# Gram matmuls mixed in among other matmuls, and one tile's turned groups placed by ScalarE

**Profiler page.** One profiled execution on the slowest core, in us unless ns is written; L12 is line 12 of the kernel. 1 busy time (PEld: TensorE's weight loads), 2 busy tenths in 40 slices (PEclk: granted clock), 3 DMA queues, 4 the chain that ended last, 5 costly groups with the idle time before them and its releaser, 6 DMA issues.

```text
span 408.5 us, 12635 instructions
## 1 busy us (share of the span) xinstructions
PE 332.2 (81%) x5412; PEld 261.6 (64%) x5412; DVE 250.4 (61%) x406; ACT 158.4 (39%) x285; POOL 263.9 (65%) x283
## 2 busy tenths in 40 slices
PE   0386668659789998899799998979699989938977
PEld 0264446447568676678578776867477867737876
DVE  1798989905967486558948494738937691230220
ACT  2233353225415262436233453346042435272433
POOL 5777777775744777777766777777747777770010
PEclk9999998968999999999999999999999999986989
DMA  5576565531531244233442253224422353320000
GB/s 138 173 188 178 180 187 131 126 94 55 146 75 51 81 104 111 78 81 83 119 99 64 69 131 97 76 71 122 103 67 78 85 126 80 85 66 17 19 21 3
DMA packets 34062, 39.42 MB, mean 96 GB/s; under 512 B 9526, under 2 KB 28043, under 8 KB 34009
## 3 DMA queue, kind: packets, MB, share of 16 engines
q0 software_dynamic: 8800, 17.89, 17.0%
q10 hardware_dynamic: 15638, 11.02, 11.3%
q1 hardware_dynamic: 9571, 9.72, 8.0%
HBM read 35.50 MB, written 0.01 MB: 87 GB/s over the span
## 4 chain that ended last, share of the span: by engine, by line
PE 51%; DVE 30%; issue 9%; DMA 4%; ACT 4%; SPq 2%; DVEq 0%
DVE onehot L463 25%; PE mlp_ps L399 14%; PE gram_ps L365 12%; PE looked_ps L339 11%; PE mlp_ps L411 7%; PE turned L351 5%; DMA ids_wide<-ids_looked 4%; DVE parts L481 2%; DVE embT L223 2%; ACT gram L213 2%; PE mlp_ps L419 2%; ACT embT L554 2%; SPq L277 1%; DMA z<-gram 0%; ACT h L600 0%
## 5 line engine op out<-in xcount | busy, mean ns | idle before, releaser
L309 POOL DMA_INDIRECT rows<-tbl,ids_now x272 | 260.2, 957 | 104.1 <-issue 73.5
L463 DVE TENSOR_SCALAR onehot<-ids_wide,row_number 128x513 fp32r<-128x513 int32 x288 | 193.3, 736 | 15.2 <-DMA ids_wide<-ids_looked 15.2
L339 PE MATMUL looked_ps<-onehot,parts 125*128 125x512 f32 x576 | 158.2, 419 | 47.1 <-DVE parts L481 27.4
L339 PEld LDWEIGHTS looked_ps<-onehot,parts 125*128 125x128 f32 x576 | 107.2, 196 | 82.4 <-DVE onehot L463 29.6
L223 DVE COPY embT<-turned 128x256 f32<-128x256 f32 (+1 forms) x84 | 48.4, 584 | 121.6 <-PE turned L351 121.5
L213 ACT COPY gram<-gram_ps 27x432 f32<-27x432 f32 x124 | 63.4, 511 | 64.9 <-PE gram_ps L365 55.9
L365 PE MATMUL gram_ps<-embT 128*27 128x27 f32 x4096 | 55.3, 197 | 23.6 <-issue 16.9
L365 PEld LDWEIGHTS gram_ps<-embT 128*27 128x27 f32 x4096 | 46.8, 108 | 37.3 <-issue 34.9
L399 PE MATMUL mlp_ps<-z,w 126*128 126x256 f32 (+1 forms) x216 | 49.8, 369 | 0.4 <-ACT y L605 0.4
L351 PE MATMUL turned<-identity,rows 128*128 128x128 f32 x272 | 45.6, 277 | 3.1 <-issue 1.7
L351 PEld LDWEIGHTS turned<-identity,rows 128*128 128x128 f32 x272 | 33.8, 141 | 12.4 <-issue 3.7
(11 more groups left out here) (22 smaller groups left out, 59.3 us busy)
## 6 DMA issues: line engine op xcount, KB each, us to landing
ids_wide<-ids_looked ACTq DMA_DIRECT2D x36, 256.5 KB, 5.0
rows<-tbl,ids_now POOLq DMA_INDIRECT x272, 3.3
gram<-tbl SPq DMA_DIRECT2D x4, 500.0 KB
embT<-tbl SPq DMA_DIRECT2D x3, 500.0 KB
bottom<-bottomT SPq DMA_DIRECT2D x8, 128.0 KB
gram<-tbl ACTq DMA_DIRECT2D x2, 500.0 KB
ids_wide<-ids_looked SPq DMA_DIRECT2D x3, 256.5 KB, 11.5
z<-gram SPq DMA_DIRECT2D x16, 39.0 KB
```

The lines of the kernel that those rows point to most:

```text
L309: pool.indirect_dma_start(rows[p][:, GATHERED.index(f), :], None, tables[f - 1], bass.IndirectOffsetOnAxis(ap=ids_now[:, slot, f - 1:f], a ...
L339: mm = pe.matmul(looked_ps[n % 2][:], parts[0:VROWS, n, part, HALF_CHUNKS * half + c, :], onehot[built(q, n, half) % BUILT][0:VROWS, c, 0: ...
L463: ins = dve.tensor_scalar(onehot[h % BUILT][:, c, :], ids_wide[:, n % WIDE_SLOTS, :, 0:RUN], row_number[:, k:k + 1], None, ALU.is_equal)
```

**Timings so far.**

- median of 3 runs: 410.21 us (408.55 to 412.37)
- profiled execution: 410.32 us, span 408.5 us
- TensorE matmul (PE) busy: 332.2 us, 81%
- TensorE weight load (PEld) busy: 261.6 us, 64%
- VectorE (DVE) busy: 250.4 us, 61%
- ScalarE (ACT) busy: 158.4 us, 39%
- GpSimd (POOL) busy: 263.9 us, 65%
- one-hot builds L463: 193.3 us, 288 instructions, 736 ns each
- placing copies L223 on VectorE: 48.4 us, 84 instructions, 584 ns each
- Gram matmuls L365: 55.3 us busy, 4096 instructions, 23.6 us idle before them, of it issue 16.9
- chain of what ended last: PE 51%, DVE 30%, issue 9%, DMA 4%, ACT 4%

**Computes.**

```python
e = jnp.stack([tbl_0[ids[:, 0]], tbl_1[ids[:, 1]], ..., tbl_25[ids[:, 25]]], axis=1)
all_emb = jnp.concatenate([bottom_output[:, None, :], embeddings], axis=1)
gram = jnp.einsum('bfd,bgd->bfg', all_emb, all_emb)
z = gram[:, _TRIU_I, _TRIU_J]
h = jnp.concatenate([z, r_bottom_output], axis=1)
h = jnp.maximum(h @ W_top1 + b_top1, 0.0)
h = jnp.maximum(h @ W_top2 + b_top2, 0.0)
y = h @ W_top3
```

**Modification.** The Gram matmuls no longer run as a block of 64. In a lookup stretch an eighth of a block (8 matmuls) follows each of the eight matmuls of a lookup half, in the first two halves; in a tower stretch a quarter follows each of the four matmuls of an output tile of the first layer, and it is now output tiles 1 and 2, before it was after 0 and 1. The waits of a Gram block now stand in front of what it is mixed into. The first tile's turned groups, which VectorE placed in the lookup stretch, are placed by ScalarE, between its moves, stagings and placements of lookups; the semaphore `group_placed` is split in two, one for each tile.

```diff
-            def look_up(q, n, half, first=False):
+            def look_up(q, n, half, first=False, gram=None):
+                if gram is not None:
+                    gram_waits(*gram)
...
-                mm.then_inc(looked_up, 1)
+                        if (c, part) == (HALF_CHUNKS - 1, PARTS - 1):
+                            mm.then_inc(looked_up, 1)
+                        if gram is not None:
+                            gram_part(*gram, PARTS * c + part, HALF_CHUNKS * PARTS)
...
+            def gram_part(i, p, h, part, of):
+
+                n = PER_QUAD // of
+                for q in range(n * part, n * part + n):
                     for c in range(NQUAD):
                         e = embT[:, P * p + (h * NQUAD + c) * PER_QUAD + q, :]
                         mm = pe.matmul(gram_ps[h][QUAD * c:QUAD * c + F, q, :], e, e, start=True, stop=True)
-                mm.then_inc(gram_done, 1)
+                if part == of - 1:
+                    mm.then_inc(gram_done, 1)
...
                 for m in range(max(len(halves), NG)):
-                    if k == 0 and m < HALVES:
-                        grams(i - 1, 1, m)
                     if m < len(halves):
-                        look_up(q, *halves[m])
-                    if k != 0 and m < HALVES:
+                        look_up(q, *halves[m], gram=(i - 1, 1, m) if m < HALVES else None)
+                    elif m < HALVES:
                         grams(i - 1, 1, m)
                     if m < NG:
                         turn(i, 0, m)
...
+                    gram = (grams_of, 0, m - 1) if grams_of is not None and 1 <= m <= HALVES else None
+                    if gram is not None:
+                        gram_waits(*gram)
                     for k, n in enumerate(chunk_rows):
...
-                    mm.then_inc(h1_done, 1)
-                    if grams_of is not None and m < HALVES:
-                        grams(grams_of, 0, m)
+                        if k == CHUNKS:
+                            mm.then_inc(h1_done, 1)
+                        if gram is not None:
+                            gram_part(*gram, k, CHUNKS + 1)
...
-                for m in range(max(len(halves), NG)):
-                    if m < NG:
-                        place(i, 0, m)
-                    if m + AHEAD < len(halves):
-                        build_onehot(q, *halves[m + AHEAD])
+                for half in halves[AHEAD:]:
+                    build_onehot(q, *half)
                 place_bottom(i, b)
                 for g in range(NG):
-                    place(i, 1, g)
+                    place(i, g)
...
             def look_up_phase(i, q=None, k=None):
-                for h in range(HALVES):
-                    move_gram(i - 1, 1, h)
...
+                halves = halves_of(k) if q is not None else []
+                for m in range(max(len(halves), NG)):
+                    if m < HALVES:
+                        move_gram(i - 1, 1, m)
+                    if k != 1 and m == HALVES - 1:
+                        place_lookups(q - 1 if q is not None else NWIDE - 1, 1, 0)
+                    if m % 2 == 1 and m < len(halves):
+                        n = halves[m][0]
+                        stage_lookup(q, n, load=q if n + WIDE_SLOTS < NL else q + 1)
+                    if m < NG:
+                        if m == 0:
+                            act.wait_ge(gram_done, HALVES * (2 * i - 1))
+                        place_group(act, act.copy, i, 0, m)
+                    if m == 2 * EARLY - 1:
+                        if k == 1:
                             place_lookups(q, 0, 0)
                         else:
+                            place_lookups(q - 1 if q is not None else NWIDE - 1, 1, 1)
```

More of the change, by code:

```diff
@@ L159, in tower @@
         group_turned = sem("group_turned")
-        group_placed = sem("group_placed")
+        group_placed = [sem(f"group_placed{p}") for p in range(2)]
         bottom_placed = sem("bottom_placed")
@@ L223, in place_group @@
             copy(embT[:, P * p:P * p + P, features[0]:features[-1] + 1:step],
-                 turned[(NG * p + g) % 2][:, 0:n, :].rearrange("p f s -> p s f")).then_inc(group_placed, 1)
+                 turned[(NG * p + g) % 2][:, 0:n, :].rearrange("p f s -> p s f")).then_inc(group_placed[p], 1)
         def pack_last(engine, queue):
@@ L347, in turn @@
                 pe.wait_ge(gathered[p][g], 16 * len(GROUPS[g]) * (i + 1))
-                if not (first and NG * p + g < 2):
-                    pe.wait_ge(group_placed, NG * (2 * i + p) + g - 1)
+                if g >= 2:
+                    pe.wait_ge(group_placed[p], NG * i + g - 1)
+                elif p == 1:
+                    pe.wait_ge(group_placed[0], NG * i + NG - 1 + g)
+                elif not first:
+                    pe.wait_ge(group_placed[1], NG * (i - 1) + NG - 1 + g)
                 for k, f in enumerate(GROUPS[g]):
@@ L352, in turn, with gram_waits @@
                 mm.then_inc(group_turned, 1)
-            def grams(i, p, h, first=False):
-                pe.wait_ge(group_placed, NG * (2 * i + p + 1))
+            def gram_waits(i, p, h, first=False):
+                pe.wait_ge(group_placed[p], NG * (i + 1))
                 pe.wait_ge(bottom_placed, i + 1)
@@ L361, in grams @@
                     pe.wait_ge(gram_moved, HALVES * (2 * i + p - 1) + h + 1)
-                for q in range(PER_QUAD):
+            def gram_part(i, p, h, part, of):
+                n = PER_QUAD // of
+                for q in range(n * part, n * part + n):
                     for c in range(NQUAD):
@@ L365, in grams @@
                         mm = pe.matmul(gram_ps[h][QUAD * c:QUAD * c + F, q, :], e, e, start=True, stop=True)
-                mm.then_inc(gram_done, 1)
+                if part == of - 1:
+                    mm.then_inc(gram_done, 1)
+            def grams(i, p, h, first=False):
+                gram_waits(i, p, h, first)
+                gram_part(i, p, h, 0, 1)
             def look_up_phase(i, q=None, k=None):
@@ L471, in place_bottom, with place @@
                 dve.tensor_copy(embT[:, :, 0], bottom[b][:]).then_inc(bottom_placed, 1)
-            def place(i, p, g):
+            def place(i, g):
                 if g == 0:
-                    dve.wait_ge(gram_done, HALVES * (2 * i + p - 1))
-                place_group(dve, dve.tensor_copy, i, p, g)
+                    dve.wait_ge(gram_done, HALVES * 2 * i)
+                place_group(dve, dve.tensor_copy, i, 1, g)
             def cast_low(n):
@@ L593, in mlp @@
                                    bias=bias1[:, m:m + 1]).then_inc(h1_ready, 1)
-                    if grams_of is not None and m < HALVES:
-                        move_gram(grams_of, 0, m)
+                    if grams_of is not None and 1 <= m <= HALVES:
+                        move_gram(grams_of, 0, m - 1)
                 for m in range(M2):
@@ L611, in look_up_phase @@
             def look_up_phase(i, q=None, k=None):
-                for h in range(HALVES):
-                    move_gram(i - 1, 1, h)
-                if k == 1:
-                    for n in range(FIRST[1], NL):
-                        if n == FIRST[1] + EARLY:
+                halves = halves_of(k) if q is not None else []
[13 more added lines that the diff above has]
+                        if k == 1:
                             place_lookups(q, 0, 0)
-                        if n + WIDE_SLOTS < NL:
-                            stage_lookup(q, n, load=q)
-                        else:
[L621 to L631, removed]
+                        else:
+                            place_lookups(q - 1 if q is not None else NWIDE - 1, 1, 1)
             for h in range(HALVES):
```

**Forecast.** Two limits were taken to alternate: TensorE busy in tower stretches, and TensorE mostly waiting for VectorE's one-hots in lookup stretches. Terms 3 - 2.4 - 4.2 + 3 = -0.6 gave 409.5 us, range 402 to 417.

**After the run.** The kernel now needs 3.9% more time.

The changed kernel took 428.4 us in the median (423.2 to 431.7), against 411.2 us for the kernel before on the same chip: a ratio of 1.039, 95% interval 1.027 to 1.050. It is slower; 409.5 us had been forecast.

What follows compares the result with a forecast made beforehand.

Steps and rivals of the forecast that it cites:

- A forecast of no change: Whole kernel: 409.5 us, terms nearly cancelling; chance 0.34 of landing within 1%.
- mixing would feed TensorE's queue more evenly: TensorE: 0.4 us for each of twelve tower-stretch bursts and 3 us of longer stalls saved, -8; net -4.2 us after switches.
- 36 added switches in the towers: Tower stretches: 36 more switches at 0.1 us each, +3.6 us.
- the sentence on the slower side: Whole kernel: 417 us if all 120 or so further switches cost 0.1 us on the path and the stalls stayed.
- late id loads in the first kind of lookup stretch: Where ScalarE stages before loading ids: VectorE starts 1.7 us later, saves 1.0 us of copies; three times, +3 us.
- the second kind: Lookup stretches with no placement in front of their staging: each gains 0.8 us, three times, -2.4 us.
- The end of the kernel: Last pair, without lookups: five more ScalarE copies of 0.6 us stand in front of its Gram, +3 us.

**Why the forecast was wrong.**

**The main cause is the mixing, in the lookup stretches.** A forecast of no change (409.5 us) met 428.4 us. With the mixing alone the kernel took 435.6 us against 412.5 us before; with the placing by ScalarE alone it took 406.8 us. With both, and only the Grams of the lookup stretches put back in blocks, it took 409.0 us. The profile shows the cost on TensorE itself: half a lookup with its eight Gram pieces lasts 5.34 us, the same matmuls one block after the other 3.61 us where the blocks don't stall. That is 1.73 us in each of 12 halves, 20.8 us. That undoing it gave 19.4 us, nearly the same, is in part luck: stalls of the blocks take some of the price back (in the first kind of stretch, of ten halves, the mixed halves cost only 1.5 us more in two stretches than blocks that stalled), and late one-hots, late placing and a clock that stayed low for longer add some. The clock's part can be estimated: one execution of the changed kernel with a mean granted clock of 0.976, not 0.93 to 0.94, took 423.2 us, 5 to 8 us less than the others.

**The step that failed: a price given to the tower's switches alone.** The forecast said that mixing would feed TensorE's queue more evenly, and took 4.2 us off for it: 7.8 us of issue stalls saved, less 36 added switches in the towers at an estimated 0.1 us. The 84 added switches in the lookup stretches (7 in each of 12 halves) were in no term of the sum; they stood only in the sentence on the slower side, at the same 0.1 us. They measured 1.73 / 7 = 0.25 us each. In the towers an output tile with its Gram measured 3.82 us, where a block that doesn't stall and a tile make 3.0 to 3.2 us, so 0.2 to 0.26 us for a switch. The saving was sized well: the idle time of issue in front of Gram matmuls fell from 16.9 to 7.8 us, 9.1 us. The price ate all of it: with stalls and all, the twelve tiles with a block took 3.57 us in the mean, and the first six towers add up to 106.2 us, before 104.7 us. The estimate of 0.1 us rested on no row: the kernel before goes into a Gram once per block, and its rows don't set the price of that apart.

**What the price is.** It is paid once for each piece, and the shortest pieces pay more. With the lookup-stretch Gram in one, two, four and eight pieces the kernel took 409.0, 412.1, 410.9 and 428.4 us, and a half without stalls 3.61, 3.65, 4.04 and 5.34 us. Between the last lookup matmul and each Gram piece lie about 0.19 us more than a lookup matmul's pace explains, whatever the number of lookups; a Gram piece of only 16 instructions takes 0.24 us where a block's pace makes 0.18. Seven more entries at 0.19 and eight pieces at 0.06 us make 1.8 us, near the 1.73 measured. Between one and four pieces the added time is small and balances with issue stalls that blocks and the longer pieces suffer (one block took 2.03 us, not 1.47). It is not the shortness of one matmul: with transposes, which use all 128 columns of the array, put singly between the same lookup matmuls, each pair took 0.34 us, as much as the two do in blocks. Nor is it the type: the lookups are fp32r and the Gram fp32, but in the towers both are fp32, and the price is there too. A Gram matmul has weights of 27 columns, and the kernel writes it to one of four groups of 32 partitions.

The Trainium skill, on its page "TensorEngine Tiling (Array Packing)", under Key Properties, has a rule with no price: "Changing tiling mode (not just tile) drains the TensorE". The traces agree with it in where a price is paid and where not, if the Gram's matmuls run in another mode than the others, which no view of the profile names.

Whether the 0.19 us is a drain or a weight load that can't be started under matmuls of the other form is not separated: the weight path stands idle for 0.24 us before each Gram piece, which fits both, while the weights of a transpose were loaded 0.21 us ahead. Nor was a piece of many small matmuls that use the whole array tried; the transposes went in one at a time, the Gram matmuls at least eight.

**The placing: the sign was wrong.** The forecast gave +3 us for late id loads in the first kind of lookup stretch (ten halves), -2.4 us for the second kind, and +3 us at the end, +3.6 us in all. Alone, the placing measured 5.8 us faster (406.8 against 412.5 us). The first kind shrank by 1.5 and 2.7 us in its two steady instances, not grew by 1; the second kind by about 2.2 us each, not 0.8. The late load is there, but it belongs to the mixing. The next two rows are from the timelines, VectorE's last one-hots of a first-kind stretch: of the kernel with the placing alone, and then of the kernel after.

```profile
195.08 10.56 DVE L487 TENSOR_SCALAR onehot<-ids_wide,row_number 128x513 fp32r<-128x513 int32 x16 [1.12 <-DMA ids_wide<-ids_looked]
```

```profile
203.73 10.57 DVE L483 TENSOR_SCALAR onehot<-ids_wide,row_number 128x513 fp32r<-128x513 int32 x16 [3.51 <-DMA ids_wide<-ids_looked]
```

The wait for ids is 1.12 us where the Grams are in blocks and 3.51 us where they are mixed. There the first two halves are done 10.9 us into the stretch, not 8.2, and ScalarE can move the second Gram only then; so it stages the first lookup, and issues the load, at 15.4 us into the stretch, before at 11.0, with the placing alone at 10.7. The forecast took 1.7 us for this delay, which measured 4.5 us, charged it to the placing, and never charged TensorE for its cause. Against the 1.12 us stand six copies fewer between the one-hots, 3.5 us, which VectorE really had on the path here.

**The end of the kernel: right.** The last pair's stretch without lookups grew by 2.5 us with the placing alone (18.0 to 20.5 us between the last two full towers), forecast 3. ScalarE's timeline of the kernel after shows the cause that the forecast named, five more copies between its moves and the Gram.

```profile
375.14 2.09 ACT L213 COPY gram<-gram_ps 27x432 f32<-27x432 f32 x4
377.14 2.16 ACT L571 COPY embT<-staged 128x768 f32<-128x768 f32 x2
379.32 1.08 ACT L223 COPY embT<-turned 128x512 f32<-128x512 f32 x2
381.24 0.65 ACT L223 COPY embT<-turned 128x512 f32<-128x512 f32 x1 [0.84 <-PE turned L362]
381.78 2.07 ACT L571 COPY embT<-staged 128x768 f32<-128x768 f32 x2
383.61 0.97 ACT L223 COPY embT<-turned 128x256 f32<-128x256 f32 x2
```

**The terms put together.** Placing alone -5.8 us (406.8 - 412.5) and mixing alone +23.1 us (435.6 - 412.5) make 17.3 us; both together measured 17.2 us (428.4 - 411.2). The two edits add up. That the sum agrees to 0.1 us is luck: the kernel before spreads over 408 to 415 us.

**What to carry to other kernels.**

Put matmuls that use one column group of the array together, and count each entry and exit as a cost: here, where no stall hides it, 0.25 us for each pair added with pieces of 8 matmuls and 0.14 us with pieces of 16; with pieces of 32 next to nothing (0.04 us), and stalls of up to 0.7 us beside it. Before finely interleaving two kinds of work on one engine, count the switches in every stretch and read the price of one from a trace, or try one stretch alone. Moving copies from an engine that others wait for to one that is 39% busy paid 1.3% even with a longer tail; judge two edits that come together one by one.

**What the runs showed of the hardware.**

The clock that TensorE was granted stayed low for longer under the fine mixing. After a wait of issue in the first Grams (4.42 us before, 3.87 us after) the clock of both kernels fell to half of full speed, 1.2 of 2.4 GHz, at about 85 us. The kernel before and then the kernel after, the same windows:

```profile
90.00:95.00 5.00, 5.00 (x89) 3.75 (x91) 0.35 (x1) 0.00 (x0) 2.87 (x4) 0.56 0.31 86
95.00:100.00 5.00, 4.57 (x105) 3.74 (x93) 3.58 (x7) 3.72 (x8) 1.98 (x3) 1.00 0.12 32
```

```profile
90.00:95.00 5.00, 5.00 (x87) 2.98 (x86) 0.70 (x2) 0.00 (x0) 2.38 (x3) 0.50 0.29 78
95.00:100.00 5.00, 5.00 (x86) 2.60 (x85) 2.01 (x4) 2.56 (x5) 1.88 (x2) 0.50 0.12 31
100.00:105.00 5.00, 5.00 (x71) 3.31 (x62) 1.89 (x3) 1.57 (x4) 0.00 (x0) 0.50 0.01 3
105.00:110.00 5.00, 5.00 (x21) 3.99 (x20) 3.07 (x6) 4.29 (x7) 3.78 (x4) 0.77 0.29 71
```

Before, the clock was full again by 95 us; with eight pieces it rose only after 105 us, when plain lookups had followed the mixed halves, though TensorE was shown busy in all of the time from 85 to 105 us. With four pieces it was at 0.74 in the window from 90 to 95 us. The first tower began 4.4 us later than before (124.58 against 120.16 us), of which 3.5 us are the two mixed halves at full clock's price; one execution of the changed kernel with a mean clock of 0.976, not 0.94, took 423.2 us. What makes the clock rise was not tried.
